# Normalising the probabilities on VectorE and splitting the input on GpSimd in a local-attention layer

## The chip, the cores and the metric

The kernel runs on one core of a Trainium2 chip. A core has TensorE (PE in the profile, with PEld for its weight loads), VectorE (DVE), ScalarE (ACT), GpSimd (POOL) and the DMA queues that SyncE (SP) issues to. Every engine works through its own list of instructions in the order in which they stand; between engines, semaphores say when a result is there. The metric is the time of one execution on the device in microseconds (us); lower is better.

## The reference, cut to what matters

The whole program is one transformer block on x of 4 x 1024 x 128: a global attention of 16 heads, then a stack of two small layers, each a local attention with 8 heads of 64 and a gated MLP. Only the local attention of those two layers is touched:

```
for l in range(2):
    h = shift_token(x)
    q, k, v = split(h @ wqkv)                       # 3 x 512 columns
    q, k = l2norm(q) * qs, l2norm(k) * ksc          # per head of 64
    q, k = rotary_xpos(q, k)                        # t*cos + rotate_half(t)*sin, scaled
    sim = q . k over the own window of 64 and the one before, masked
    attn = softmax(sim);  o = attn . v              # per window of 64
    x = x + o @ wo
    ... LayerNorm, MLP ...
```

## The kernel before, in words

`add_local_attention` handles 32 tiles of 128 tokens (4 sequences of 8). Z holds x with the 128 model columns on the partitions. It is software-pipelined: all engines run `for i in ROUNDS`, and in one round each engine works on several tiles that are at different stages. The order inside a round is the order in which the calls stand in each engine's loop; nothing else schedules it.

What a tile t goes through, with the line numbers of the profile:

- `split_tile` (L1264, L1266): Z's 128x128 tile is rounded to fp32r (`zt` half 0), and the rest is taken as Z minus that (`zt` half 1). So three matmuls give nearly fp32 accuracy. It runs five rounds ahead; `zt` has two buffers, so it waits for `v_ready` of the tile two before.
- `project_qk`, `project_v` on PE (L1054 to L1056), copies by ACT (L1183, L1207).
- `turn_cos` on DVE (L1276) and `turn_sin` on GpSimd (L1372, L1373, two multiplications of 128x512 from SBUF) make the two terms of the rotation; `rotate` on DVE (L1296) adds them. `turn_sin` of a tile waits for `turned`, which is `rotate` of the tile before, since `t2` has one buffer.
- `squares` (L1286, L1289), then `normalise_k` on DVE (L1304) scales the rotated k by its norm. PE then transposes q and k (L1119), ACT copies them (L1216, L1223).
- `scores(e, t)` on PE (L1086, L1090) for the even heads (e = 0) and the odd heads (e = 1); `maxima(e, t)` on DVE: a TENSOR_REDUCE from PSUM (L1311) and a tiny TENSOR_TENSOR of 128x4 (L1315) whose two inputs lie in SBUF. It gives `nm`, on which ACT's exponentials `exps(e, t)` wait (L1172).
- ACT's exponentials leave `pb` and the row sums; `reciprocal(e, t)` on DVE (L1321); `normalise(e, t)` multiplies `pb` by it: one TENSOR_TENSOR of 128x512 (L1360), on GpSimd before the change.
- `turn_probs` on PE (L1106), copies (L1232), `outputs` (L1137), `product` (L1146) and `add_to_z` on DVE (L1329). Every fourth tile `carry_halo` (L1336, DVE) copies the last window of kT.

The code of all this is below.

Of the kernel before, what the change touches and what calls it, by code (L numbers as in the profile page):

```python
# [5 lines left out]
F32 = mybir.dt.float32  # L6
F32R = mybir.dt.float32r
BF16 = mybir.dt.bfloat16
ALU = mybir.AluOpType
# [4 lines left out]
P = 128  # L14
# [15 lines left out]
@contextmanager  # L30
def semaphores(nc, suffix=""):

    held = []

    def sem(name):
        held.append(nc.alloc_semaphore(name=name + suffix))
        return held[-1]
    yield sem
    nc.clear_and_free_semaphores(held)
    nc.all_engine_barrier()  # L40
# [926 lines left out]
def add_local_attention(nc, m, layer):  # L967
# [7 lines left out]
    NP = LH // 2  # L975
    HALO = WIN
    ROUNDS = range(-5, NT + 2)
    with ExitStack() as ctx:
        sb = lambda n, s, d=F32: ctx.enter_context(nc.sbuf_tensor(f"{n}_l{layer}", s, d))
        ps = lambda n, s=(P, CH): ctx.enter_context(nc.psum_tensor(f"{n}_l{layer}", list(s), F32))  # L980
        sem = ctx.enter_context(semaphores(nc, f"_l{layer}"))
        w = m.layers[layer]
        wh, wl, wo, tab = w.wh, w.wl, w.wo, w.tab
        zt = sb("zt", [P, 2, 2, P], F32R)
# [4 lines left out]
        ss = sb("ss", [P, 2 * LH])  # L989
        lg = sb("lg", [P, 2 * LH])  # L990
        r = sb("r", [P, X, 2 * LH])
        qT = sb("qT", [P, NP, P])
        kT = sb("kT", [P, NP, HALO + X * P])
        v = sb("v", [P, X, CH])
        vs = sb("vs", [P, X, CH])
        pb = sb("pb", [P, 2, NP, P])
# [3 lines left out]
        rs = sb("rs", [P, 2, NP])  # L1000
# [3 lines left out]
        s_ps = ps("s_ps", (P, 2, CH))  # L1004
        v_ps, ta_ps, tb_ps, o_ps = ps("v_ps"), ps("ta_ps"), ps("tb_ps"), ps("o_ps")

        ready = sem("lready")
        zt_hi, zt_ready = sem("zt_hi"), sem("zt_ready")
        qk_ready, qk_copied, sq_ready, summed, ss_ready, lg_ready, r_ready = (
            sem("qk_ready"), sem("qk_copied"), sem("sq_ready"), sem("summed"), sem("ss_ready"), sem("lg_ready"), sem("r_ready"))  # L1010
# [1 line left out]
        v_ready, v_copied = sem("v_ready"), sem("v_copied")  # L1012
# [7 lines left out]
        rs_ready = [sem(f"rs{e}_ready") for e in range(2)]  # L1020
        pn_ready = [sem(f"pn{e}_ready") for e in range(2)]
# [5 lines left out]
        def zoff(t):  # L1027

            return (t // TILES) * ZW + P * (t % TILES)
# [6 lines left out]
        def real(t):  # L1036
            return 0 <= t < NT

        @block.sync
        def _(sp):  # L1040
            sp.wait_ge(ready, 1)
            for t in range(NT):
                x = t % X
                sp.wait_ge(v_copied, t + 1)
                if t >= 3:
                    sp.wait_ge(o_ready, t - 2)
                sp.dma_start(vs[64:P, x, :], v[0:64, x, :]).then_inc(v_shifted[x], 16)
                if t < NT - 1:
                    sp.dma_start(vs[0:64, (x + 1) % X, :], v[64:P, x, :]).then_inc(v_shifted[x], 16)
# [205 lines left out]

        @block.vector
        def _(dve):
            def split_tile(t):
                if not real(t):
                    return  # L1260
                if t >= 2:
                    dve.wait_ge(v_ready, t - 1)
                z = m.Z[:, zoff(t):zoff(t) + P]
                dve.tensor_copy(zt[:, t % 2, 0, :], z).then_inc(zt_hi, 1)  # L1264
                dve.wait_ge(zt_hi, t + 1)
                dve.tensor_tensor(zt[:, t % 2, 1, :], z, zt[:, t % 2, 0, :].bitcast(F32), ALU.subtract).then_inc(zt_ready, 1)  # L1266

            def turn_cos(t):

                if not real(t):  # L1270
                    return
                dve.wait_ge(qk_copied, t + 1)
                if t >= 2:
                    dve.wait_ge(tq_ready, t - 1)
                    dve.wait_ge(tk_ready, t - 1)
                dve.tensor_tensor(t1[:, t % 2, :, :].rearrange("p n (h d) -> p n h d", d=LD),  # L1276
                                  qk[:, t % 2, :, :].rearrange("p n (h d) -> p n h d", d=LD),
                                  table(0, t % TILES, slice(0, LD)), ALU.mult).then_inc(cos_done, 1)

            def squares(t):  # L1280
                if not real(t):
                    return
                dve.wait_ge(sq_ready, t + 1)
                if t >= 1:
                    dve.wait_ge(lg_ready, t)
                dve.tensor_reduce(ss[:, :], sq[:, :, :].rearrange("p n (h d) -> p (n h) d", d=LD), AX.X, ALU.add)\  # L1286
                   .then_inc(summed, 1)
                dve.wait_ge(summed, t + 1)
                dve.tensor_scalar(ss[:, :], ss[:, :], 1e-24, None, ALU.max).then_inc(ss_ready, 1)  # L1289

            def rotate(t):
                if not real(t):
                    return
                dve.wait_ge(cos_done, t + 1)
                dve.wait_ge(sin_done, t + 1)
                dve.tensor_tensor(t1[:, t % 2, :, :], t1[:, t % 2, :, :], t2[:, :, :], ALU.add).then_inc(turned, 1)  # L1296

            def normalise_k(t):
                if not real(t):
                    return  # L1300
                dve.wait_ge(turned, t + 1)
                dve.wait_ge(r_ready, t + 1)
                k = t1[:, t % 2, 1, :].rearrange("p (h d) -> p h d", d=LD)
                dve.tensor_tensor(k, k, r[:, t % X, LH:2 * LH].unsqueeze(2).broadcast_to([P, LH, LD]), ALU.mult)\  # L1304
                   .then_inc(rot_ready, 1)

            def maxima(e, t):
                if not real(t):
                    return
                dve.wait_ge(s_ready[e], t + 1)  # L1310
                dve.tensor_reduce(mx[:, e, :], s_ps[:, e, :].rearrange("p (q w) -> p q w", q=NP), AX.X, ALU.max,  # L1311
                                  negate=True).then_inc(mx_done[e], 1)
                dve.wait_ge(mx_done[e], t + 1)
                rq = r[:, t % X, 0:LH].rearrange("p (q a) -> p a q", a=2)[:, e, :]
                dve.tensor_tensor(nm[:, e, :], mx[:, e, :], rq, ALU.mult).then_inc(nm_ready[e], 1)  # L1315

            def reciprocal(e, t):
                if not real(t):
                    return
                dve.wait_ge(exp_done[e], t + 1)  # L1320
                dve.reciprocal(rs[:, e, :], sums[:, e, :]).then_inc(rs_ready[e], 1)  # L1321

            def add_to_z(t):
                if not real(t):
                    return
                dve.wait_ge(wo_ready, t + 1)
                for rows, o in ((slice(0, 64), 0), (slice(64, P), 1)):
                    z = m.Z[rows, zoff(t) + o:zoff(t) + o + P]
                    ins = dve.tensor_tensor(z, z, o_ps[rows, 0:P], ALU.add)  # L1329
                ins.then_inc(z_done, 1)  # L1330

            def carry_halo(t):

                if real(t) and t % X == X - 1 and t < NT - 1:
                    dve.wait_ge(kT_ready, t + 1)
                    dve.tensor_copy(kT[:, :, 0:HALO], kT[:, :, X * P:X * P + HALO]).then_inc(halo, 1)  # L1336

            dve.memset(vs[0:64, 0, :], 0.0)
            dve.memset(kT[:, :, 0:HALO], 0.0).then_inc(ready, 1)
            for i in ROUNDS:  # L1340
                squares(i + 2)
                turn_cos(i + 2)
                reciprocal(1, i)
                split_tile(i + 5)
                maxima(0, i + 1)
                carry_halo(i + 1)
                rotate(i + 2)
                add_to_z(i - 1)
                maxima(1, i + 1)
                reciprocal(0, i + 1)  # L1350
                normalise_k(i + 2)

        @block.gpsimd
        def _(pool):
            def normalise(e, t):
                if not real(t):
                    return
                pool.wait_ge(rs_ready[e], t + 1)
                p = pb[:, e, :, :]
                pool.tensor_tensor(p, p, rs[:, e, :].unsqueeze(2).broadcast_to([P, NP, P]), ALU.mult).then_inc(pn_ready[e], 1)  # L1360

            def turn_sin(t):

                if not real(t):
                    return
                pool.wait_ge(qk_copied, t + 1)
                if t >= 1:
                    pool.wait_ge(turned, t)
                q = qk[:, t % 2, :, :].rearrange("p n (h d) -> p n h d", d=LD)
                o = t2[:, :, :].rearrange("p n (h d) -> p n h d", d=LD)  # L1370
                lo, hi = slice(0, LD // 2), slice(LD // 2, LD)
                pool.tensor_tensor(o[:, :, :, lo], q[:, :, :, hi], table(1, t % TILES, lo), ALU.mult)  # L1372
                pool.tensor_tensor(o[:, :, :, hi], q[:, :, :, lo], table(1, t % TILES, hi), ALU.mult).then_inc(sin_done, 1)  # L1373

            for i in ROUNDS:
                turn_sin(i + 2)
                normalise(0, i)
                normalise(1, i)


def add_mlp(nc, m, layer, out=None):
# [233 lines left out]
```

## Time and profile before

| | |
|---|---|
| time, median of 3 runs | 2202.36 us (2201.33 to 2204.0) |
| the profiled execution's own time | 2201.29 us |
| its span | 2199.5 us |
| busy PE / DVE / ACT / POOL | 93% / 71% / 72% / 38% |
| first local attention | from about 1393 to about 1699 us of the span |
| second local attention | from about 1795 to about 2101 us |

The busy shares are of the whole span, of which more than half is the global attention. What the change is worth is read inside the two stretches of local attention. There a row of the timeline says: start, duration, engine, line, operation, output from inputs with their shapes; in brackets how long the engine was idle before it and what ended that. Two instructions of one engine overlap in the records by some hundredths of a microsecond, since the next begins to be handled before the last has drained.

### The profile page before, as it was taken

What the parts mean: (1) busy time and instruction counts of PE and PEld (TensorE: products, weight loads), DVE (VectorE), ACT (ScalarE), POOL (GpSimd) and SP (SyncE); (2) the same over time, 40 slices, a digit from 0 to 9 for tenths busy, and PEclk for the clock granted to TensorE, in tenths of its full rate; (3) what the DMA queues carried; (4) which work ended last, traced back from release to release, by engine and by line L of the source; (5) the groups of instructions that cost most, each with busy time, mean ns of one, the idle gap of its engine ahead of it and who ended that gap; (6) DMA issues with size and microseconds to landing.
All of it is one profiled execution on the core that took longest, in us unless ns stands there. A gap on an engine that the chain in (4) does not pass through costs nothing. (4 is left out here: it accounts for less than half of the span.)

```text
span 2199.5 us, 41188 instructions
## 1 busy us (share of the span) xinstructions
PE 2036.7 (93%) x15377; PEld 1561.4 (71%) x15441; DVE 1570.0 (71%) x2761; ACT 1582.8 (72%) x3975; POOL 841.2 (38%) x623
## 2 busy tenths in 40 slices
PE   5699999999999999999999996599998889999978
PEld 3477777777777777777777772477776457777735
DVE  3666666666666666666666663599996569999947
ACT  2477767676776767677776765699998439999952
POOL 1533333333333333333333332455554115555520
PEclk9799999999999999999999997799999899999989
DMA  5000001100011000011100003011110001111101
GB/s 187 21 13 16 16 16 28 24 17 15 11 20 30 18 16 15 15 23 23 18 16 16 20 22 113 17 33 31 31 30 18 1 15 25 31 31 31 28 1 39
DMA packets 96794, 59.88 MB, mean 27 GB/s; under 512 B 71267, under 2 KB 79885, under 8 KB 96021
## 3 DMA queue, kind: packets, MB, share of 16 engines
q1 hardware_dynamic: 96596, 57.25, 10.9%
q8 instruction: 124, 2.03, 0.5%
q14 instruction: 74, 0.60, 0.1%
HBM read 34.16 MB, written 6.55 MB: 19 GB/s over the span
## 5 line engine op out<-in xcount | busy, mean ns | idle before, releaser
L723 ACT ACTIVATE p32A<-scA,nm 128x896 f32<-128x896 f32 (+3 forms) x257 | 245.3, 954 | 257.3 <-DVE nm L813 256.5
L875 POOL TENSOR_TENSOR qh<-qf,zero 128x512 fp32r<-128x512 f32 x130 | 135.1, 1039 | 583.7 <-DVE qf L785 583.7
L811 DVE TENSOR_TENSOR scA<-scA,nat 128x128 f32<-128x128 f32 x257 | 77.0, 300 | 302.6 <-PE scA L538 302.6
L813 DVE TENSOR_REDUCE nm<-scA 128x1 f32<-128x896 f32 (+3 forms) x257 | 263.3, 1025 | 8.8
L737 ACT ACTIVATE ptA<-turned 128x512 f32<-128x512 f32 (+3 forms) x512 | 245.0, 513 | 14.4 <-PE turned L575 14.0
L575 PE MATMUL turned<-ident,p32A 128*128 128x128 f32 x1664 | 247.8, 278 | 0.0
L1172 ACT ACTIVATE pb_l<-s_ps_l,nm_l,r_l 128x128 f32<-128x128 f32 x512 | 228.5, 468 | 13.2 <-DVE nm_l L1315 11.8
L883 POOL TENSOR_TENSOR ot<-oh,rb 64x1024 f32<-64x1024 f32 x65 | 154.7, 2380 | 215.6 <-DMA rb<-denominators 215.5
L575 PEld LDWEIGHTS turned<-ident,p32A 128*128 128x128 f32 x1664 | 186.5, 140 | 67.8 <-issue 65.3
L587 PE MATMUL po<-ptA,v 128*64 128x256 f32 (+1 forms) x1804 | 230.1, 365 | 0.0
L1360 POOL TENSOR_TENSOR pb_l<-pb_l,rs_l 128x512 f32<-128x512 f32 x128 | 160.3, 1252 | 128.8 <-DVE rs_l L1321 128.8
L536 PE MATMUL scA<-kh,qh 128*128 128x512 f32 (+3 forms) x514 | 195.4, 380 | 1.6 <-ACT p32A L723 1.6
L537 PE MATMUL scA<-kl,qh 128*128 128x512 f32 (+3 forms) x514 | 184.4, 359 | 0.0
L538 PE MATMUL scA<-kh,ql 128*128 128x512 f32 (+3 forms) x514 | 184.1, 358 | 0.0
L587 PEld LDWEIGHTS po<-ptA,v 128*64 128x64 f32 x1804 | 143.6, 137 | 48.7 <-issue 0.4
L877 POOL TENSOR_TENSOR ql<-qf,qh 128x512 fp32r<-128x512 f32 x130 | 167.7, 1290 | 10.2
L1372 POOL TENSOR_TENSOR t_l<-qk_l,tab_of 128x512 f32<-128x512 f32 x64 | 83.2, 1300 | 222.5 <-DVE t_l L1296 152.0
L1090 PE MATMUL s_ps_l<-kT_l,qT_l 64*64 64x128 f32 x2048 | 142.6, 279 | 23.8 <-issue 19.6
L800 DVE TENSOR_TENSOR oh<-oh,po 64x512 f32<-64x512 f32 x129 | 89.1, 691 | 90.3 <-ACT oh L743 90.3
L723 ACT ACTIVATE p32B<-scB,nm 128x128 f32<-128x128 f32 (+3 forms) x257 | 135.1, 526 | 1.6
L1090 PEld LDWEIGHTS s_ps_l<-kT_l,qT_l 64*64 64x64 f32 x2048 | 111.0, 135 | 35.4 <-issue 35.4
L813 DVE TENSOR_REDUCE nm<-scB 128x1 f32<-128x128 f32 (+3 forms) x257 | 126.1, 491 | 8.8
(202 smaller groups left out, 5441.8 us busy)
## 6 DMA issues: line engine op xcount, KB each, us to landing
rb<-denominators SPq DMA_DIRECT2D x64, 256.0 KB, 4.0
vs_l<-v_l SPq DMA_DIRECT2D x126, 128.0 KB, 2.3
split_weights<-whl SPq DMA_DIRECT2D x2, 2048.0 KB, 7.0
wts<-split_weights SPq DMA_DIRECT2D x10, 384.0 KB, 4.1
X<-in_xT_dram SPq DMA_DIRECT2D x1, 2048.0 KB
tab_of<-in_rot_dram SPq DMA_DIRECT2D x2, 1024.0 KB
out_dram<-X SPq DMA_DIRECT2D x8, 256.0 KB, 2.0
w<-in_qkv_dram SPq DMA_DIRECT2D x1, 1536.0 KB, 7.4
```

The lines of the kernel that those rows point to most:

```text
L536: pe.matmul(out, w_hi, x_hi, start=True, stop=False)
L537: pe.matmul(out, w_hi, x_lo, start=False, stop=False)
L538: return pe.matmul(out, w_lo, x_hi, start=False, stop=True)
L575: mm = pe.transpose(turned[l][:, P * (at + j - j0):P * (at + j - j0) + P], src[:, P * j:P * j + P], m.ident[:, :])
L587: mm = pe.matmul(po[half, to], v[r][:, j, h, :], pt[b][:, j, cols], start=(j < 2), stop=(j >= t), skip_group_check=True)
L723: act.activation(p32[s][u % 2][:, 0:w], sc[s][:, 0:w], ACT.Exp, bias=nm[:, s, u % 2:u % 2 + 1], accum_out=den[:, e, t:t + 1]).then_inc(exp ...
L737: act.activation(half_block(pt, t, j0, j1), src, ACT.Copy).then_inc(pt_ready, 1)
L813: dve.tensor_reduce(nm[:, s, u % 2:u % 2 + 1], sc[s][:, 0:w], AX.X, ALU.max, negate=True).then_inc(mx_ready[s], 1)
L877: pool.tensor_tensor(ql[qs][:, x], qf[:, 1 - c, :], qh[qs][:, x].bitcast(F32), ALU.subtract).then_inc(ql_ready, 1)
L1090: mm = pe.matmul(s_ps[64 * win:64 * win + 64, e, P * q:P * q + P], qT[rows, q, 64 * win:64 * win + 64], kT[rows, q, P * x + 64 * win:P * x ...
L1172: ins = act.activation(pb[:, e, q, :], s_ps[:, e, P * q:P * q + P], ACT.Exp, bias=nm[:, e, q:q + 1], scale=r[:, t % X, h:h + 1], accum_out ...
L1360: pool.tensor_tensor(p, p, rs[:, e, :].unsqueeze(2).broadcast_to([P, NP, P]), ALU.mult).then_inc(pn_ready[e], 1)
```

## The change

Two pieces of work swap engines. `split_tile` goes from DVE to GpSimd; there the rounding copy becomes an addition of a column of zeros (`zero`, new, set once by a MEMSET). `normalise` goes from GpSimd to DVE: `normalise(1, i)` takes the place in DVE's round where `split_tile` stood, and `normalise(0, i + 1)` is put behind `reciprocal(0, i + 1)`, ahead of `normalise_k`. GpSimd's round is now `turn_sin(i + 2)` and `split_tile(i + 5)`.

```
@@ add_local_attention @@
+        zero = sb("zero", [P, 1])
...
-        ready = sem("lready")
+        ready, zeroed = sem("lready"), sem("zeroed")
...
         @block.vector
-            def split_tile(t):
-                ...
-                if t >= 2:
-                    dve.wait_ge(v_ready, t - 1)
-                z = m.Z[:, zoff(t):zoff(t) + P]
-                dve.tensor_copy(zt[:, t % 2, 0, :], z).then_inc(zt_hi, 1)
-                dve.wait_ge(zt_hi, t + 1)
-                dve.tensor_tensor(zt[:, t % 2, 1, :], z, zt[:, t % 2, 0, :].bitcast(F32), ALU.subtract).then_inc(zt_ready, 1)
...
+            def normalise(e, t):
+                ...
+                dve.wait_ge(rs_ready[e], t + 1)
+                p = pb[:, e, :, :]
+                dve.tensor_tensor(p, p, rs[:, e, :].unsqueeze(2).broadcast_to([P, NP, P]), ALU.mult).then_inc(pn_ready[e], 1)
...
                 reciprocal(1, i)
-                split_tile(i + 5)
+                normalise(1, i)
                 maxima(0, i + 1)
                 carry_halo(i + 1)
                 rotate(i + 2)
                 add_to_z(i - 1)
                 maxima(1, i + 1)
                 reciprocal(0, i + 1)
+                normalise(0, i + 1)
                 normalise_k(i + 2)

         @block.gpsimd
-            def normalise(e, t):
-                ...
-                pool.wait_ge(rs_ready[e], t + 1)
-                p = pb[:, e, :, :]
-                pool.tensor_tensor(p, p, rs[:, e, :].unsqueeze(2).broadcast_to([P, NP, P]), ALU.mult).then_inc(pn_ready[e], 1)
+            def split_tile(t):
+                ...
+                if t >= 2:
+                    pool.wait_ge(v_ready, t - 1)
+                z = m.Z[:, zoff(t):zoff(t) + P]
+                pool.tensor_tensor(zt[:, t % 2, 0, :], z, zero[:, :].broadcast_to([P, P]), ALU.add).then_inc(zt_hi, 1)
+                pool.wait_ge(zt_hi, t + 1)
+                pool.tensor_tensor(zt[:, t % 2, 1, :], z, zt[:, t % 2, 0, :].bitcast(F32), ALU.subtract).then_inc(zt_ready, 1)
...
+            pool.memset(zero[:, :], 0.0).then_inc(zeroed, 1)
+            pool.wait_ge(zeroed, 1)
             for i in ROUNDS:
                 turn_sin(i + 2)
-                normalise(0, i)
-                normalise(1, i)
+                split_tile(i + 5)
```

DVE's row from the odd heads' reciprocal to `normalise_k`, in a round in the middle of a layer, before:

```order
L1321 RECIPROCAL rs_l<-sums_l 128x4
L1264 CAST zt_l<-Z 128x128
L1266 TENSOR_TENSOR zt_l<-Z,zt_l 128x128
L1311 TENSOR_REDUCE mx_l<-s_ps_l 128x4
L1315 TENSOR_TENSOR nm_l<-mx_l,r_l 128x4
L1296 TENSOR_TENSOR t_l<-t_l 128x1024
L1329 TENSOR_TENSOR Z<-Z,o_ps_l 64x128 x2
L1311 TENSOR_REDUCE mx_l<-s_ps_l 128x4
L1315 TENSOR_TENSOR nm_l<-mx_l,r_l 128x4
L1321 RECIPROCAL rs_l<-sums_l 128x4
L1304 TENSOR_TENSOR t_l<-t_l,r_l 128x512
```

and the same stretch now (the lines have moved by a few: L1312 is the reciprocal, L1302 and L1306 are `maxima`, L1287 is `rotate`, L1295 is `normalise_k`, L1319 is the new `normalise`):

```order
L1312 RECIPROCAL rs_l<-sums_l 128x4
L1319 TENSOR_TENSOR pb_l<-pb_l,rs_l 128x512
L1302 TENSOR_REDUCE mx_l<-s_ps_l 128x4
L1306 TENSOR_TENSOR nm_l<-mx_l,r_l 128x4
L1287 TENSOR_TENSOR t_l<-t_l 128x1024
L1327 TENSOR_TENSOR Z<-Z,o_ps_l 64x128 x2
L1302 TENSOR_REDUCE mx_l<-s_ps_l 128x4
L1306 TENSOR_TENSOR nm_l<-mx_l,r_l 128x4
L1312 RECIPROCAL rs_l<-sums_l 128x4
L1319 TENSOR_TENSOR pb_l<-pb_l,rs_l 128x512
L1295 TENSOR_TENSOR t_l<-t_l,r_l 128x512
```

The two instructions of the split are gone from between the reciprocal and the even heads' maxima, with one multiplication in their place; a second multiplication stands between the even heads' reciprocal and `normalise_k`.

GpSimd's round and the beginning of the next one, before:

```order
L1372 TENSOR_TENSOR t_l<-qk_l,tab_of 128x16x32
L1373 TENSOR_TENSOR t_l<-qk_l,tab_of 128x16x32
L1360 TENSOR_TENSOR pb_l<-pb_l,rs_l 128x512 x2
L1372 TENSOR_TENSOR t_l<-qk_l,tab_of 128x16x32
```

and now (L1374 and L1375 are `turn_sin`, L1360 and L1362 the split):

```order
L1360 TENSOR_TENSOR zt_l<-Z,zero_l 128x128
L1362 TENSOR_TENSOR zt_l<-Z,zt_l 128x128
L1374 TENSOR_TENSOR t_l<-qk_l,tab_of 128x16x32
L1375 TENSOR_TENSOR t_l<-qk_l,tab_of 128x16x32
L1360 TENSOR_TENSOR zt_l<-Z,zero_l 128x128
L1362 TENSOR_TENSOR zt_l<-Z,zt_l 128x128
```

`turn_sin` still leads GpSimd's round; what follows it are two instructions of 128 columns in place of two of 512.

## Rows read from the trace of the kernel before

**Rows 1.** Busy time by stretch: us, then each engine's busy us, clock, DMA.

```profile
1806.10:1843.60 37.50, 32.76 (x301) 26.55 (x304) 32.93 (x56) 31.29 (x91) 18.56 (x16) 0.86 0.13 29
1660.08:1686.88 26.80, 23.03 (x283) 18.86 (x285) 22.94 (x41) 24.02 (x76) 13.58 (x11) 1.00 0.11 26
1442.18:1660.08 217.90, 208.14 (x2357) 171.00 (x2380) 213.54 (x367) 215.25 (x626) 120.77 (x97) 1.00 0.13 31
1843.60:2061.32 217.72, 208.18 (x2357) 171.04 (x2380) 213.36 (x368) 215.21 (x626) 120.60 (x97) 1.00 0.13 31
```

**Rows 2.** Timeline of one round in mid-layer: start us, us, engine, line, operation.

```profile
1488.39 0.39 PE L1056 MATMUL v_ps_l<-wh_of,zt_l 128*128 128x512 f32 x1
...
1489.21 1.20 DVE L1286 TENSOR_REDUCE ss_l<-sq_l 128x16 f32<-128x1024 f32 x1
...
1491.33 1.09 PE L1090 MATMUL s_ps_l<-kT_l,qT_l 64*64 64x128 f32 x16 [0.25 <-issue]
...
1491.70 0.17 DVE L1321 RECIPROCAL rs_l<-sums_l 128x4 f32<-128x4 f32 x1
...
1491.95 1.04 POOL L1360 TENSOR_TENSOR pb_l<-pb_l,rs_l 128x512 f32<-128x512 f32 x1 [1.77 <-DVE rs_l L1321]
1492.02 1.12 DVE L1266 TENSOR_TENSOR zt_l<-Z,zt_l 128x128 fp32r<-128x128 f32 x1
...
1493.06 0.68 DVE L1311 TENSOR_REDUCE mx_l<-s_ps_l 128x4 f32<-128x512 f32 x1
...
1493.85 1.22 DVE L1296 TENSOR_TENSOR t_l<-t_l 128x1024 f32<-128x1024 f32 x1
...
1494.05 1.09 PE L1090 MATMUL s_ps_l<-kT_l,qT_l 64*64 64x128 f32 x16
...
1495.22 1.29 POOL L1372 TENSOR_TENSOR t_l<-qk_l,tab_of 128x512 f32<-128x512 f32 x1 [2.23 <-DVE t_l L1296]
...
1495.61 0.69 DVE L1311 TENSOR_REDUCE mx_l<-s_ps_l 128x4 f32<-128x512 f32 x1
...
1496.33 0.20 DVE L1315 TENSOR_TENSOR nm_l<-mx_l,r_l 128x4 f32<-128x4 f32 x1
1496.46 0.17 DVE L1321 RECIPROCAL rs_l<-sums_l 128x4 f32<-128x4 f32 x1
1496.47 1.30 POOL L1373 TENSOR_TENSOR t_l<-qk_l,tab_of 128x512 f32<-128x512 f32 x1
...
1496.55 1.77 DVE L1304 TENSOR_TENSOR t_l<-t_l,r_l 128x512 f32<-128x512 f32 x1
```

**Rows 3.** The same view near the layer's end, where no split runs.

```profile
1665.02 0.69 DVE L1311 TENSOR_REDUCE mx_l<-s_ps_l 128x4 f32<-128x512 f32 x1 [0.60 <-PE s_ps_l L1090]
...
1665.83 1.22 DVE L1296 TENSOR_TENSOR t_l<-t_l 128x1024 f32<-128x1024 f32 x1
...
1667.20 1.27 POOL L1372 TENSOR_TENSOR t_l<-qk_l,tab_of 128x512 f32<-128x512 f32 x1 [1.66 <-DVE t_l L1296]
...
1667.74 0.69 DVE L1311 TENSOR_REDUCE mx_l<-s_ps_l 128x4 f32<-128x512 f32 x1 [0.19 <-PE s_ps_l L1090]
...
1668.42 1.30 POOL L1373 TENSOR_TENSOR t_l<-qk_l,tab_of 128x512 f32<-128x512 f32 x1
1668.46 1.27 DVE L1315 TENSOR_TENSOR nm_l<-mx_l,r_l 128x4 f32<-128x4 f32 x1
...
1669.75 0.66 DVE L1304 TENSOR_TENSOR t_l<-t_l,r_l 128x512 f32<-128x512 f32 x1
...
1670.33 1.21 DVE L1286 TENSOR_REDUCE ss_l<-sq_l 128x16 f32<-128x1024 f32 x1
```

**Rows 4.** Groups of GpSimd instructions: count, busy us, mean ns, idle before.

```profile
L877 POOL TENSOR_TENSOR ql<-qf,qh 128x512 fp32r<-128x512 f32 x130 | 167.7, 1290 | 10.2
...
L875 POOL TENSOR_TENSOR qh<-qf,zero 128x512 fp32r<-128x512 f32 x130 | 135.1, 1039 | 583.7 <-DVE qf L785 583.7
...
L960 POOL TENSOR_TENSOR wl_of<-w,wh_of 128x1536 fp32r<-128x1536 f32 x2 | 6.8, 3424 | 5.6 <-ACT w1h_of L950 5.6
```

More of the change, by code:

```diff
@@ L1257, in _ @@
         def _(dve):
-            def split_tile(t):
-                if not real(t):
-                    return
-                if t >= 2:
-                    dve.wait_ge(v_ready, t - 1)
-                z = m.Z[:, zoff(t):zoff(t) + P]
-                dve.tensor_copy(zt[:, t % 2, 0, :], z).then_inc(zt_hi, 1)
-                dve.wait_ge(zt_hi, t + 1)
-                dve.tensor_tensor(zt[:, t % 2, 1, :], z, zt[:, t % 2, 0, :].bitcast(F32), ALU.subtract).then_inc(zt_ready, 1)
             def turn_cos(t):
@@ L1321, in reciprocal @@
                 dve.reciprocal(rs[:, e, :], sums[:, e, :]).then_inc(rs_ready[e], 1)
+            def normalise(e, t):
+                if not real(t):
+                    return
+                dve.wait_ge(rs_ready[e], t + 1)
+                p = pb[:, e, :, :]
+                dve.tensor_tensor(p, p, rs[:, e, :].unsqueeze(2).broadcast_to([P, NP, P]), ALU.mult).then_inc(pn_ready[e], 1)
             def add_to_z(t):
```

## The prediction

> **What bounds the kernel now.** First the table of busy time by stretch, cut to the local attention. In mid-layer 24 rounds take 217.90 us in the first layer and 217.72 in the second [rows 1]. The reader should see four engines' figures there: DVE 213.5, ACT 215.3, PE 208.1, POOL 120.8. Three engines look full, so the table cannot say which one sets the round, and GpSimd alone has room. (DVE's and ACT's figures count overlapping records.)
>
> Then the timeline of one round, 9.03 us long [rows 2]. I call T the start of `squares` (1489.21). No DVE row there carries an idle time. Two are far longer than their work: the split's subtraction, 1.12 us on 128 columns, ends 0.15 behind the end of a GpSimd multiplication (1491.95 + 1.04 = 1492.99), and `normalise_k` takes 1.77 us and ends 0.55 behind the second half of `turn_sin` (1496.47 + 1.30 = 1497.77); where GpSimd is idle the same instruction takes 0.66 [rows 3]. So a DVE instruction with two SBUF inputs stands still while a GpSimd instruction that came first is running. These two stalls, about 0.83 (1.12 less 0.29, an estimate with 0.29 from 0.15 of work behind the lock and the 0.14 of overhead seen in 0.69-0.55) and 1.1 us, lie on DVE's round, and DVE's round is what sets the time. The next T is L1304's end less 0.08 (1498.24).
>
> Last, the timeline near the layer's end, where there is no split left: DVE runs earlier, its wait for the odd heads' scores appears, and then the tiny L1315 takes 1.27 us, since it starts 0.04 behind L1373 [rows 3].
>
> **The change part by part.**
>
> *Split off DVE, `normalise(1)` in its place.* Before, from the reciprocal to `maxima(0)` 1493.06-1491.70 = 1.36 us pass [rows 2]. Now: reciprocal 0.17, semaphore 0.03 (1496.33 less 1495.61+0.69), one multiplication of 128x512 that holds DVE 0.58 (1670.33-1669.75, `normalise_k`, same size, also with a broadcast second input [rows 3]). Sum 0.78: **0.58 gained**, since GpSimd runs nothing at that place any more. So `maxima(0)` could start at T+3.27 instead of T+3.85. What is late next: the even heads' scores end at 1491.33+1.09 = T+3.21, and a waiting `maxima` starts some 0.04 behind. So PE is ready at T+3.25; the whole gain is used, and nothing beyond it could be.
>
> *`rotate` and `turn_sin`.* `rotate` follows `maxima(0)` by 0.79 and takes 1.22, so it ends at R = T+5.28 (before T+5.86). `turn_sin` starts at R+0.15, its second half at R+1.37 to R+1.40, its end is R+2.70 (1495.22, 1496.47, 1497.77 against R = 1495.07 [rows 2]). It moves with R.
>
> *`normalise(0)` added.* It needs the reciprocal (start R+1.39, 0.17+0.03 later = R+1.59), so it always comes behind the start of `turn_sin`'s second half and inherits `normalise_k`'s stall: it ends at R+2.70+0.55 = R+3.25, `normalise_k` 0.58 later. **0.58 lost.** Next T = R+2.70+0.55-0.08+0.58 = R+3.75; the round is 5.28+3.75 = 9.03: no change. Call this case A.
>
> *The edit that is not in the diff: the odd heads' `nm`.* PE's second scores end 2.72 behind the first (1494.05-1491.33), at T+5.93, and `maxima(1)` can start no sooner than T+5.97 = R+0.69. Before it started at R+0.54, and its `nm` at R+1.26 [rows 2]; there PE's result had been ready. Now `nm` starts 0.72 behind, at R+1.41, where L1373 is already running. The rows near the end show this very distance [rows 3]: R = 1665.83+1.22 = 1667.05, `maxima(1)` R+0.69, L1373 R+1.37, `nm` R+1.41, finished only at R+2.68. Then the reciprocal (R+2.61 to 2.78), `normalise(0)` from R+2.81, `normalise_k` from R+3.39, next T = R+3.97. The round is 5.28+3.97 = **9.25, 0.22 more**. Case B. ACT gets its `nm` 1.2 us later too. Its kT copy then ends near T+1.6, before PE has finished its previous matmuls, so I charge nothing for it.
>
> How many rounds: every fourth round carries the halo copy (217.90-24x9.03 = 1.2 us, 0.2 for each of 6 [rows 1]), which moves R but not PE's scores; `nm` is then at R+1.21 and slips in as it does today. Of 2x24 rounds, 36 pay 0.22: **+7.9 us**. Bounds of the term: 0 (A everywhere) and 48x0.22 = 10.6.
>
> *The split on GpSimd.* The subtraction, by the two lengths of the same operation, costs (3424-1290)/1024 = 2.08 ns a column over 0.22 us fixed, so 0.49 us for 128; the addition of zeros is 1.04 for 512 [rows 4], and at most 0.49 for 128. Together under 1 us, in a queue that loses two multiplications of 1.04 and more: room is no question. It waits for `v_ready`, which comes 2.67 behind the odd scores (1488.39+0.39+9.03 = 1497.81 against 1495.14), so at R+3.32. By then both DVE multiplications have started or `normalise_k` has just its turn; the split then runs beside `squares`, a reduction with a single input that lasts 1.21 us. The data are needed a round later. I take 0; the upper end is the rival below.
>
> *Edges.* Near the end two rounds a layer hold `turn_sin` but no split. The three intervals before the last `normalise_k` take 26.80 us [rows 1]; two of them already run as case B with `normalise` on GpSimd, and 9.25 each would save about 0.3 a layer. The last tile's multiplication is 0.66 instead of 1.04: 0.35 a layer. At the start, GpSimd splits while DVE clears buffers; a later first tile could cost up to one GpSimd multiplication, 1.04, while the splits of the fill no longer stand in DVE's queue. The fill stretch is 37.50 us where four rounds and a halo copy would be 36.3 [rows 1]; I take -0.5, bounds -1.2 and +1.0 a layer. Sum of edges: 2x(-0.3-0.35-0.5) = **-2.3 us**, bounds -3.7 and +0.7. The new MEMSET of one column falls in GpSimd's idle start and is covered by the same bound.
>
> *Sum.* 7.9-2.3 = +5.6 on the profiled 2201.29 (span 2199.5 and 1.8 around it) is 2206.9; the median of the runs shown is 1.1 above that execution, so **2208 us**. For B alone I expect 2203 to 2213.
>
> **The rivals.**
>
> *A, the trade is even (chance 0.22).* `nm` wins the race for its place because `maxima(1)` comes 0.1 us earlier than I work out. For it: the margin is 0.01 to 0.04 us. Against it: the same distance of R+1.41 loses in [rows 3]. Time: 2202.4-2.3 = 2200, within 2198 to 2203.
>
> *The split slips in between DVE's two multiplications (0.17).* The addition is released at about R+3.35, inside `normalise(0)` (R+2.81 to R+3.47), and `normalise_k` is handled from R+3.39. If the one that has waited longest gets the port, `normalise_k` is held for the addition's 0.3 to 0.49, on DVE's round: 36x0.4 = +14, so 2222. For it: nearest in time to it, L1315 at R+1.26 does get its turn ahead of the L1373 that follows L1372 at once. Against it: the 0.22 fixed part of a GpSimd instruction makes its real claim come about 0.2 behind its start, when `normalise_k` has begun. The Trainium skill, page "SBUF — State Buffer", section "Who interferes with whom", says that issue order, not the shape of the operations, decides who is blocked. By that rule the addition would go first and the time be 2222.
>
> *Faster: the edges give more and the middle nothing (0.13).* Place: the fill of each layer. In the second layer it is 1.2 us over the steady pace at a granted clock of 0.86 [rows 1]. If the middle runs as A, the splits no longer hold DVE up in the fill and PE's clock is full there, the fill drops to 36.3 and the tail by 0.65: 2x(-1.2-0.65) = -3.7, and the removal of stalls elsewhere in the fill could double it: 2195 to 2199, centre 2197. It decides if the fill stretch shrinks by 1.5 us or more with mid-layer rounds at 9.03. Against a larger gain: PE has 208.1 of 217.9 us busy, so even without any stall a round could lose at most 0.4.
>
> *Not what it says (0.03).* GpSimd late with a split, so that PE waits for it: two buffers and a whole round of lead speak against it. The remaining 0.45 is B, 2208.
>
> **How the numbers follow.** What a measurement of this kernel can tell from no change is about 0.2%, 4.4 us: below 2198.0 is faster, above 2206.8 slower. B falls slower in about two thirds of its weight (0.30), the slipping split and the late split wholly (0.20); A is same with 0.21 and B with 0.15; the faster rival gives faster in 0.11 of its 0.13, A 0.01. Faster 0.12, same 0.38, slower 0.50. The range: A's lower end with part of the faster rival, 2198, up to the slipping split in most rounds, 2223.
>
> **What would show it.** In mid-layer, rounds of 9.25 us with every fourth one different; L1306 (`nm`, odd heads) about 1.27 us long in three rounds of four; `normalise(0)` 0.66 in those and about 1.5 in the fourth; `normalise(1)` 0.66 always; `maxima(0)` with next to no idle time; the split's two instructions of 0.5 us beside `squares`. A is right if L1306 stays at 0.2 and `normalise(0)` ends 0.55 behind `turn_sin`. The slipping split shows as a `normalise_k` of 1 us or more behind an unstalled `normalise(0)`. I am wrong altogether if DVE shows idle time in mid-layer, or the round falls below 9.0.

## The result, and the profile after

The changed kernel takes 2224.7 us in the median of 4 runs (2219.8 to 2229.2) against 2202.7 for the kernel before (2201.3 to 2204.0): a ratio of 1.010, 95% interval 1.0071 to 1.0128. It is slower, by about 22 us where 6 were forecast, and it lies 1.7 us above the stated range of 2198 to 2223. The profiled execution took 2220.68 us with a span of 2218.9, 19.4 us more than before.

Busy time by stretch, for 24 rounds in the middle of each layer, six of them with the halo copy (the first window runs from the start of the sixth `squares` to that of the thirtieth, the second from just before the fifth to the twenty-ninth; columns as in [rows 1]):

```profile
1443.38:1669.00 225.62, 213.74 (x2376) 170.55 (x2376) 217.91 (x368) 213.37 (x625) 90.32 (x96) 1.00 0.13 30
1845.97:2072.57 226.60, 213.91 (x2376) 170.73 (x2376) 219.07 (x367) 213.79 (x627) 90.94 (x98) 1.00 0.13 30
```

Before, such 24 rounds took 217.9 and 217.7 us [rows 1]. (From `squares` to `squares`, the second layer's 24 rounds take 226.4 us.) GpSimd has 30 us less to do in each layer and the 24 rounds together are 8 to 9 us longer. Taken apart by the starts of `squares` (fill from the first memset of a layer up to the fifth, drain from the twenty-ninth on), the two local attentions together gave: the fill +1.6 us, the 48 middle rounds +16.4 (452.0 for 435.6), the drain +1.1. That is 19.1 of the 19.4.

The middle rounds come in a few lengths. Of 36 rounds without the halo copy 27 last 9.55 to 9.63 us and 9 last 9.09 to 9.11; of the 12 with it 11 last 9.26 to 9.28 and one 9.84. Before, it was 9.01 to 9.04 and 9.21 or 9.22 in every one. The groups of DVE instructions in the first layer's middle (count, busy us, mean ns, idle before them):

```profile
L1319 DVE TENSOR_TENSOR pb_l<-pb_l,rs_l 128x512 f32<-128x512 f32 x48 | 44.4, 925 | 1.6
L1302 DVE TENSOR_REDUCE mx_l<-s_ps_l 128x4 f32<-128x512 f32 x48 | 33.0, 688 | 3.0 <-PE s_ps_l L1091 2.3
...
L1306 DVE TENSOR_TENSOR nm_l<-mx_l,r_l 128x4 f32<-128x4 f32 x48 | 21.9, 455 | 1.6
L1295 DVE TENSOR_TENSOR t_l<-t_l,r_l 128x512 f32<-128x512 f32 x25 | 19.7, 786 | 0.0
```

The smallest instruction of the list, `nm` of 128x4 (L1306), has a mean of 455 ns where its work is 160. `normalise_k` (L1295) has a mean of 786 where 680 is its unstalled length. DVE is hardly ever idle, as the last column shows.

Two rounds that stand one behind the other, from the timeline (start us, us, engine, line, operation). First one in which `nm` of the odd heads is quick, then one in which it is not:

```profile
1491.00 1.21 DVE L1277 TENSOR_REDUCE ss_l<-sq_l 128x16 f32<-128x1024 f32 x1
...
1495.11 1.23 DVE L1287 TENSOR_TENSOR t_l<-t_l 128x1024 f32<-128x1024 f32 x1
...
1496.48 1.28 POOL L1374 TENSOR_TENSOR t_l<-qk_l,tab_of 128x512 f32<-128x512 f32 x1 [5.08 <-DVE t_l L1287]
1496.98 0.69 DVE L1302 TENSOR_REDUCE mx_l<-s_ps_l 128x4 f32<-128x512 f32 x1 [0.15 <-PE s_ps_l L1091]
1497.70 0.16 DVE L1306 TENSOR_TENSOR nm_l<-mx_l,r_l 128x4 f32<-128x4 f32 x1
1497.71 1.32 POOL L1375 TENSOR_TENSOR t_l<-qk_l,tab_of 128x512 f32<-128x512 f32 x1
...
1497.99 1.58 DVE L1319 TENSOR_TENSOR pb_l<-pb_l,rs_l 128x512 f32<-128x512 f32 x1
1499.50 0.68 DVE L1295 TENSOR_TENSOR t_l<-t_l,r_l 128x512 f32<-128x512 f32 x1
1499.69 0.75 POOL L1360 TENSOR_TENSOR zt_l<-Z,zero_l 128x128 fp32r<-128x128 f32 x1 [0.66 <-PE v_ps_l L1057]
1500.10 1.21 DVE L1277 TENSOR_REDUCE ss_l<-sq_l 128x16 f32<-128x1024 f32 x1
...
1503.41 0.68 DVE L1302 TENSOR_REDUCE mx_l<-s_ps_l 128x4 f32<-128x512 f32 x1
...
1504.21 1.23 DVE L1287 TENSOR_TENSOR t_l<-t_l 128x1024 f32<-128x1024 f32 x1
...
1506.81 1.30 POOL L1375 TENSOR_TENSOR t_l<-qk_l,tab_of 128x512 f32<-128x512 f32 x1
1506.81 1.32 DVE L1306 TENSOR_TENSOR nm_l<-mx_l,r_l 128x4 f32<-128x4 f32 x1
...
1508.25 0.69 DVE L1319 TENSOR_TENSOR pb_l<-pb_l,rs_l 128x512 f32<-128x512 f32 x1
...
1508.79 0.41 POOL L1360 TENSOR_TENSOR zt_l<-Z,zero_l 128x128 fp32r<-128x128 f32 x1 [0.67 <-PE v_ps_l L1057]
1508.86 0.89 DVE L1295 TENSOR_TENSOR t_l<-t_l,r_l 128x512 f32<-128x512 f32 x1
...
1509.67 1.20 DVE L1277 TENSOR_REDUCE ss_l<-sq_l 128x16 f32<-128x1024 f32 x1
```

The reader should see a race that is nearly a tie. In the first round `nm` starts 0.01 ahead of the second half of `turn_sin` (L1375) and takes 0.16. In the second both start at 1506.81 and it takes 1.32. The first round is 9.10 long, the second 9.57. The recorded starts do not always name the winner: over the 48 middle rounds `nm` is lost (1.30 to 1.32 us) in 26, in 13 of them 0.01 or 0.02 behind and in 13 level or 0.01 ahead; in the nine short rounds it is quick, also level or 0.01 ahead. (The 27th long round, 9.63, and the halo round of 9.84 are others: `rotate` comes 0.35 late there, `nm` wins, and the slip described next costs its part.) In the second round shown there is one more thing: the split's addition (L1360, 0.41) starts 0.07 before `normalise_k` (L1295), which then takes 0.89 and not 0.68. In the first it starts behind it, and is itself the one that waits (0.75). Before, `nm` started 0.14 ahead [rows 2].

### The profile page after: what moved, and what is told of

The parts are those of the page before. It is cut to its first block and busy times, and to the rows that moved or that the text cites. A ratio compares the mean times of both kernels' runs of the same rounds, so it can differ in the third digit from the quotient of the medians.

```text
span 2218.9 us, 41254 instructions
## 1 busy us (share of the span) xinstructions
PE 2054.1 (93%) x15441; PEld 1562.4 (70%) x15441; DVE 1588.3 (72%) x2761; ACT 1582.5 (71%) x3975; POOL 766.0 (35%) x625
## 3 DMA queue, kind: packets, MB, share of 16 engines
q1 hardware_dynamic: 96596, 57.25, 10.9%
## 5 line engine op out<-in xcount | busy, mean ns | idle before, releaser
L737 ACT ACTIVATE ptA<-turned 128x512 f32<-128x512 f32 (+3 forms) x512 | 245.5, 514 | 14.3 <-PE turned L575 14.3
L575 PEld LDWEIGHTS turned<-ident,p32A 128*128 128x128 f32 x1664 | 186.4, 140 | 67.8 <-issue 65.3
L1374 POOL TENSOR_TENSOR t_l<-qk_l,tab_of 128x512 f32<-128x512 f32 x64 | 82.7, 1292 | 297.1 <-DVE t_l L1287 297.1
L1319 DVE TENSOR_TENSOR pb_l<-pb_l,rs_l 128x512 f32<-128x512 f32 x128 | 112.7, 880 | 4.4
```

What stands on the lines that cost most here:

```text
L575: mm = pe.transpose(turned[l][:, P * (at + j - j0):P * (at + j - j0) + P], src[:, P * j:P * j + P], m.ident[:, :])
L737: act.activation(half_block(pt, t, j0, j1), src, ACT.Copy).then_inc(pt_ready, 1)
```

## The experiments

Theory 1 (race): the rounds lose because `nm` of the odd heads comes behind the second half of `turn_sin`, and the split's addition then slips in ahead of `normalise_k`. Theory 2 (load): the swap gives DVE more work, and DVE sets the round. Every kernel was timed against the kernel before on its own chip. The chips differ by some us (before: 2202.7, 2199.3, 2200.5 and 2211.2), so times are compared by their ratios. But a ratio takes in the whole program: in the 13 profiles the first local attention begins anywhere from 1388.3 to 1402.2 us, before any of the edits can act. So where two ratios lie close, the lengths of the rounds say more.

| run | ratio to before | 95% interval | median us | middle rounds without halo copy |
|---|---|---|---|---|
| changed kernel | 1.010 | 1.0071 to 1.0128 | 2224.7 | 9.56 (27 of 36), 9.10 (9) |
| split after `normalise_k` | 1.0085 | 1.0070 to 1.0100 | 2216.6 | 9.35 (30), 9.10 (5), 9.44 |
| changed, no odd `nm` | 1.0027 | 1.0015 to 1.0039 | 2203.6 | 9.08 (34), 9.6 (2) |
| before, no odd `nm` | 0.9877 | 0.9860 to 0.9893 | 2170.8 | 8.61 (33), 9.8 (3) |
| changed, second sin after `normalise_k` | 0.9918 | 0.9903 to 0.9933 | 2180.4 | 8.62 to 8.70 (34) |
| normalise on DVE alone | 1.0165 | 1.0144 to 1.0186 | 2235.5 | 9.54 to 9.57 (34), 9.9 (2) |
| split on GpSimd alone | 0.9909 | 0.9888 to 0.9930 | 2179.0 | 8.56 to 8.70 |
| before, second sin after `normalise_k` | 0.9905 | 0.9883 to 0.9928 | 2179.1 | 8.61 to 8.70 |
| changed, with a useless memset | 1.0050 | 1.0030 to 1.0070 | 2211.4 | 9.10 |
| changed kernel again | 1.0103 | 1.0084 to 1.0123 | 2235.3 | 9.56 (30), 9.10 (6) |
| split alone, second sin after `normalise_k` | 0.9868 | 0.9853 to 0.9882 | 2180.9 | 8.57 to 8.70 (34) |
| memset and split after `normalise_k` | 1.0052 | 1.0037 to 1.0067 | 2222.5 | 9.10 (32), 9.35 (4) |

**The split held back.** In the changed kernel's `split_tile`:

```
                 if t >= 2:
                     pool.wait_ge(v_ready, t - 1)
+                if t >= 4:
+                    pool.wait_ge(rot_ready, t - 3)
```

> The changed kernel, with one wait more: GpSimd starts the split of a tile only when normalise_k of DVE's running round is done, so that its addition can't come between DVE's two multiplications. The theory of the lost race with the slipping split says: the rounds of 9.56 us in which the odd heads' nm takes 1.31 us fall to 9.35, normalise_k takes 0.68 in each, and the time falls by 0.21 for each of some 30 to 40 such rounds, to 2213 to 2219 us. The rival, that DVE simply has more work in the changed kernel, expects no change: 2220 to 2229.

Measured: 2216.6, ratio 1.0085. The intervals of this ratio and of the changed kernel's overlap; the trace does not leave it open. One round of it with a lost `nm`, DVE alone:

```profile
1501.98 1.21 DVE L1277 TENSOR_REDUCE ss_l<-sq_l 128x16 f32<-128x1024 f32 x1
...
1508.69 1.31 DVE L1306 TENSOR_TENSOR nm_l<-mx_l,r_l 128x4 f32<-128x4 f32 x1
...
1510.12 0.69 DVE L1319 TENSOR_TENSOR pb_l<-pb_l,rs_l 128x512 f32<-128x512 f32 x1
1510.73 0.68 DVE L1295 TENSOR_TENSOR t_l<-t_l,r_l 128x512 f32<-128x512 f32 x1
```

`normalise_k` is back at 0.68 behind an `nm` of 1.31, and the lost rounds last 9.35 in place of 9.56. The 48 middle rounds took 447.2 us against 452.0 in the changed kernel, though `nm` was lost in 30 of them here and in 26 there. So the slipping addition costs 0.21 in each lost round, and the wait of `nm` the rest, 0.25 (9.35 against 9.10).

**Without the odd heads' nm.** In both kernels `maxima(1)` ends behind its reduction, and the odd heads' exponentials wait for `mx_done[1]`, take `mx` as bias and a column of ones as scale:

```
-                act.wait_ge(nm_ready[e], t + 1)
+                act.wait_ge((nm_ready[0], mx_done[1])[e], t + 1)
-                                         bias=nm[:, e, q:q + 1], scale=r[:, t % X, h:h + 1],
+                                         bias=(nm, mx)[e][:, e, q:q + 1], scale=(ones[:, 0:1] if e else r[:, t % X, h:h + 1]),
+                if e == 1:
+                    return
                 dve.wait_ge(mx_done[e], t + 1)
```

> The changed kernel without the odd heads' nm (the small 128x4 multiplication on DVE is left out; the odd heads' exponentials take the maxima themselves and a scale of one, so the output is not the reference's). If the time was lost because this instruction comes behind the second half of turn_sin in most rounds, all mid-layer rounds now take 9.0 to 9.1 us (9.3 with the halo copy) and the time is 2200 to 2206. If it was lost because DVE has more work, only the instruction's own 0.1 us a round goes: 2214 to 2224.

> The control: the same left out of the kernel before (odd heads' nm gone, maxima and a scale of one in its place, output not the reference's). There this instruction slips in ahead of the second half of turn_sin in mid-layer, and normalise_k is held until turn_sin ends anyway: both theories expect 9.0 us rounds as before, with one or two stalls less at each layer's end: 2198 to 2203 us.

Measured: the changed kernel falls to 1.0027 of the kernel before, with nearly all middle rounds at 9.08, as theory 1 has it. The instruction's own work would have been 0.1 us a round, some 5 us in all; some 16 went, 13.0 of them in the middle rounds (439.0 us for 452.0). The control missed by far: the kernel before falls to 2170.8, where 2198 to 2203 was expected. I had held that `normalise_k` there is stalled by `turn_sin` anyway. But without `nm` it comes earlier, and wins the same race that `nm` loses:

```profile
1506.89 0.18 DVE L1324 RECIPROCAL rs_l<-sums_l 128x4 f32<-128x4 f32 x1
1506.98 0.66 DVE L1305 TENSOR_TENSOR t_l<-t_l,r_l 128x512 f32<-128x512 f32 x1
1507.02 1.78 POOL L1377 TENSOR_TENSOR t_l<-qk_l,tab_of 128x512 f32<-128x512 f32 x1
```

These are rows of the kernel before without `nm` (L1305 is `normalise_k`, L1377 the second half of `turn_sin`). `normalise_k` starts 0.04 ahead and takes 0.66; the GpSimd instruction waits instead and takes 1.78. In [rows 2] it is the other way round, 1.77 and 1.30. The round is 8.61. So the kernel before also lost 0.4 us a round to this order (its 48 middle rounds fall from 435.6 to 416.9).

**The second half of turn_sin behind normalise_k.** One wait between the two GpSimd instructions, in the changed kernel and in the one before:

```
                 pool.tensor_tensor(o[:, :, :, lo], q[:, :, :, hi], table(1, t % TILES, lo), ALU.mult)
+                if t >= 1:
+                    pool.wait_ge(rot_ready, t)
                 pool.tensor_tensor(o[:, :, :, hi], q[:, :, :, lo], table(1, t % TILES, hi), ALU.mult).then_inc(sin_done, 1)
```

> The changed kernel, with the second half of turn_sin waiting for normalise_k of the tile before. Then the odd heads' nm, normalise(0) and normalise_k run unstalled behind the first half, and the second half lies beside squares, a reduction. If the shared port decides, mid-layer rounds fall below those of both kernels, to 8.8 to 9.0 us, and the time to 2190 to 2202. If DVE's amount of work decides, the round stays at 9.3 or more and the time above 2214.

> The kernel before, with the second half of turn_sin waiting for normalise_k of the tile before (as the changed kernel had in the run with that wait, 2180). If the gain there came from the order of turn_sin against DVE alone, this one gains as much or more: 2165 to 2182. If the changed placement of the split and the normalisations helps once the race is out of the way, this one ends between that and the kernel before: 2183 to 2197, with normalise(0) on GpSimd pushed behind the second half and TensorE waiting for it.

Measured: 0.9918 and 0.9905. With this wait the changed kernel is 1.8% faster than without, and faster than the kernel before it; at 2180.4 us it is some 10 us below the range that was expected. The groups of DVE in its middle rounds:

```profile
L1319 DVE TENSOR_TENSOR pb_l<-pb_l,rs_l 128x512 f32<-128x512 f32 x51 | 35.3, 693 | 1.7
L1302 DVE TENSOR_REDUCE mx_l<-s_ps_l 128x4 f32<-128x512 f32 x50 | 34.6, 692 | 11.5 <-PE s_ps_l L1091 11.3
...
L1295 DVE TENSOR_TENSOR t_l<-t_l,r_l 128x512 f32<-128x512 f32 x25 | 17.1, 685 | 0.0
...
L1306 DVE TENSOR_TENSOR nm_l<-mx_l,r_l 128x4 f32<-128x4 f32 x50 | 8.3, 167 | 1.7
```

The stalls of these three are gone (693, 685 and 167 ns against 925, 786 and 455), and DVE, which has exactly the same instructions as in the changed kernel, now waits for TensorE. That ends theory 2 as it stood: the amount of work on DVE allows 8.7 us a round. The kernel before with the same wait reaches the same time, but there the stall only moves: `nm` (0.20) and `normalise_k` (0.66) are free, and the split's cast and subtraction are held instead, by GpSimd's two normalisations, which now follow the later second half at once:

```profile
1503.37 3.10 POOL L1360 TENSOR_TENSOR pb_l<-pb_l,rs_l 128x512 f32<-128x512 f32 x2
...
1504.58 0.97 DVE L1264 CAST zt_l<-Z 128x128 fp32r<-128x128 f32 x1
1505.59 1.03 DVE L1266 TENSOR_TENSOR zt_l<-Z,zt_l 128x128 fp32r<-128x128 f32 x1
```

Without the wait only the subtraction was held (1.12 in [rows 2]); the cast took 0.20. The 48 middle rounds take 417.1 us in the changed kernel with the wait and 416.8 in the kernel before with it. Once the second half of `turn_sin` is out of the way, the swap neither gains nor loses anything that these runs can tell.

**Each half of the change alone.** `normalise` on DVE with the split still on DVE behind `normalise(1)`; and the split on GpSimd behind both normalisations, which stay there:

```
 normalise on DVE alone, DVE's round:    reciprocal(1, i); normalise(1, i); split_tile(i + 5); maxima(0, i + 1); ...
                                         reciprocal(0, i + 1); normalise(0, i + 1); normalise_k(i + 2)
 split on GpSimd alone, GpSimd's round:  turn_sin(i + 2); normalise(0, i); normalise(1, i); split_tile(i + 5)
```

> Half of the change: normalise moves to DVE, the split stays on DVE behind normalise(1). Both theories expect a slower kernel; the lock theory says how: the split, no longer stalled, costs DVE 0.5 us, so R (the end of rotate) falls where it was before, the odd heads' nm wins its place in every round (0.2 us long), normalise(0) stands behind turn_sin, and the round is 9.6 us. 48 rounds at 0.6 more than before: 2225 to 2235 us.

> The other half: the split moves to GpSimd, behind both normalisations, which stay there. DVE has 1.3 us less to do in a round. If DVE's amount of work decided, the round would fall to the other engines' 8.7 and the time to 2185 or less. By the lock theory maxima(0) waits for PE, the odd heads' nm or normalise_k still stands behind turn_sin, and the split now stands between rotate and turn_sin: rounds of 8.8 to 9.15 us, 2190 to 2206.

Measured: 1.0165 and 0.9909. The normalisation on DVE is the half that costs: rounds of 9.56 where 9.6 was worked out (the time lies 0.5 us above the range given), with `nm` at 0.2 and `normalise(0)` at 1.65 behind `turn_sin`. The split on GpSimd is the half that helps, more than I expected of it (2179 against 2190 to 2206). Here theory 2 was nearer: with 1.3 us less on DVE the round falls to the level of the others. The rows say why I missed it:

```profile
1511.35 1.21 DVE L1287 TENSOR_TENSOR t_l<-t_l 128x1024 f32<-128x1024 f32 x1
1511.49 1.39 POOL L1360 TENSOR_TENSOR zt_l<-Z,zt_l 128x128 fp32r<-128x128 f32 x1
...
1512.85 1.27 POOL L1372 TENSOR_TENSOR t_l<-qk_l,tab_of 128x512 f32<-128x512 f32 x1
...
1513.97 0.16 DVE L1306 TENSOR_TENSOR nm_l<-mx_l,r_l 128x4 f32<-128x4 f32 x1
...
1514.08 1.28 POOL L1373 TENSOR_TENSOR t_l<-qk_l,tab_of 128x512 f32<-128x512 f32 x1
1514.15 1.76 DVE L1295 TENSOR_TENSOR t_l<-t_l,r_l 128x512 f32<-128x512 f32 x1
```

The end of the split (L1360) waits for `rotate` (L1287, end 1512.56), so `turn_sin` (L1372) starts 0.29 behind `rotate` and not 0.15; its second half comes 0.1 later, and `nm`, which starts 1.41 behind `rotate` as in [rows 3], is ahead of it by 0.11. I had seen that the split might stand before `turn_sin`, and had not worked out that this turns the race. `normalise_k` is stalled as before (1.76), and in the rounds without halo copy that costs nothing now, since `maxima(0)` waits for TensorE all the same (in those with it, it costs 0.2; see the last three runs).

**More work, less time.** In the changed kernel a memset whose result nobody reads:

```
                 maxima(0, i + 1)
+                if real(i + 1):
+                    dve.memset(idle[:, :], 0.0)        # 128 x 64
                 carry_halo(i + 1)
```

> The changed kernel with a useless memset of 128x64 on DVE between maxima(0) and rotate, in each round, some 0.1 us long. It delays rotate and so turn_sin, but not TensorE's scores, as the halo copy does in every fourth round. If the race of the odd heads' nm against the second half of turn_sin is what costs the time, more work makes the kernel faster: nm wins in each round, no round takes 9.56 us, the rounds are 9.2, and the time is 2204 to 2214. If work on DVE is what costs, it gets slower by 48 times 0.1: 2225 to 2233.

Measured: 2211.4, ratio 1.0050 (1.0030 to 1.0070), where the changed kernel has 1.010. DVE has one instruction more in each round and all 36 middle rounds without halo copy last 9.10 or 9.11. The timeline of one:

```profile
1506.84 0.11 DVE L1346 MEMSET idle_l<- 128x64 f32 x1
1506.87 1.16 DVE L1288 TENSOR_TENSOR t_l<-t_l 128x1024 f32<-128x1024 f32 x1
...
1508.67 0.69 DVE L1303 TENSOR_REDUCE mx_l<-s_ps_l 128x4 f32<-128x512 f32 x1 [0.15 <-PE s_ps_l L1092]
1509.39 0.16 DVE L1307 TENSOR_TENSOR nm_l<-mx_l,r_l 128x4 f32<-128x4 f32 x1
1509.40 1.32 POOL L1378 TENSOR_TENSOR t_l<-qk_l,tab_of 128x512 f32<-128x512 f32 x1
```

The memset moved much less than the 0.1 us that was expected of it. `rotate` (L1288) starts 0.07 later behind `squares` than in the changed kernel, but takes 1.16 and not 1.23, and the first half of `turn_sin` starts later by about 0.01 in the mean (5.483 behind `squares` for 5.475 in the lost rounds). With this `nm` is quick in each round, with a recorded start 0.00 or 0.01 ahead. More work and less time is the cleanest sign that a race, and not the load, makes 9.10 into 9.56: the 48 middle rounds take 439.1 us, as they do without `nm` (439.0), against 452.0. That the shift of 0.01 is what decides is not shown; it is only what the records have. The intervals of the two ratios end at 1.0070 and begin at 1.0071, and the lengths of the rounds decide.

**The last three.** The changed kernel again; the split alone with the wait inside `turn_sin`; and the memset together with the split held back (the edits are those above).

> The changed kernel itself, on the same chip as the two below: 2219 to 2230 us, with the spread of several us that comes from how often the odd heads' nm loses.

> The split alone on GpSimd (2179 by itself), and the second half of turn_sin waiting for normalise_k (2179 and 2180 with the two other placements). If all three stand at a floor of TensorE and ScalarE, 8.6 to 8.7 us a round, the two together bring nothing more: 2174 to 2183. If each took away a stall of its own, the sum is 2160 or less. If GpSimd, which then holds turn_sin, both normalisations and the split, becomes late, it is above 2185.

> The changed kernel with the useless memset (nm wins) and with the split held until normalise_k is done (nothing slips in). By my account of the loss all rounds are then 9.10, with the halo copy 9.3, and the time is what the swap costs without the race: 2202 to 2209, some 2 to 4 below the run with the memset alone.

Measured: the changed kernel has 1.0103 again; its time in us lies above what I wrote since this chip is slower for the kernel before too. The split with the wait has 0.9868, 1.3% below the kernel before on its chip. That it is the best version is not shown: the kernel before is slower by 8 to 12 us on this chip than on the others, and in us the version with the wait in the changed kernel (2180.4) and in the kernel before (2179.1) stand level with it (2180.9), with 417.1, 416.8 and 417.1 us for the 48 middle rounds. Against the split alone it gains in the halo rounds (8.79 for 9.02), 3.1 us in all over both layers' middles. That is the floor that was expected, not the sum of two gains, and by the profile it is TensorE's. In 23 middle rounds (columns as in [rows 1]):

```profile
1446.15:1645.83 199.68, 199.68 (x2278) 163.83 (x2277) 153.89 (x305) 198.96 (x599) 149.13 (x138) 1.00 0.14 32
```

PE is busy for the whole of the stretch, DVE for 153.9 of 199.7 us. The third missed: holding the split back brings nothing on top of the memset (1.0052 for 1.0050). The reason stands in the traces: where `nm` wins, the addition starts behind `normalise_k` anyway, so there was nothing to take away. And `nm` did not win everywhere: it was lost in 4 rounds of 36, with a recorded start 0.00 to 0.02 ahead. Nor is 1.005, 11 us, the 2 to 4 that the rounds of 9.10 explain (48 x 0.07 = 3.4). Between the profiles of the kernel with the memset and of the kernel before, 10.9 us apart, the middle rounds make 3.5. Fill and drain together make 4.1 (190.4 for 186.4), and 3.1 lie ahead of the first local attention, where the swap does nothing. How much of the fill and drain is the swap and how much chance stays open: they took 189.0 and 193.3 us in the two profiles of the changed kernel, and TensorE's granted clock in the fill is not full (0.86 in [rows 1]).

## Why the prediction was wrong, point by point

- **What bounds the kernel: right.** DVE's round with its stalls behind GpSimd set the time. In the kernel before, the wait inside `turn_sin` took 1.1 us of stall from `normalise_k`, gave 0.8 back to the split's cast, and 0.95% of the time went. The prediction's bound for a round without stalls, at most 0.4 to gain, held: 9.03 became 8.62.
- **The first swap, 0.58 gained and `maxima(0)` at T+3.27: right, 0.04 too small.** Measured T+3.31 (L1302 at 1503.41 against L1277 at 1500.10). A normalisation holds DVE 0.61, not 0.58.
- **Case A, a round of 9.03: mis-sized by 0.07.** Measured 9.10 in the nine rounds where `nm` won; two normalisations at 0.61 and a slightly later `rotate` (T+5.34 for T+5.28) make it up.
- **The lost race, `nm` at R+1.41 and finished 1.27 later: right in kind.** Measured R+1.37, 1.31 long. I took it as lost in all 36 rounds without halo copy, as if it stood a clear 0.04 behind. It was lost in 26 of them, a near tie (in a second profile of the same kernel it was lost in 29). That the halo rounds would win was right.
- **The round of case B, 9.25, with the slip of the split put at 0: this is the step that failed.** Without the split it is 9.35 (0.10 from the same small terms, as the last rounds of a layer and the run with the split held back show). With it it is 9.56. I had put the slip of the addition ahead of `normalise_k` aside as a rival with a chance of 0.17, on the argument that a GpSimd instruction makes its claim 0.2 behind its start. The rows decide against that argument: the addition starts 0.07 ahead and goes first. The Trainium skill, page "SBUF — State Buffer", section "Who interferes with whom", has this outcome in its rule that issue order decides who is blocked, and in both rounds shown the trace agrees: 0.07 ahead it goes first, 0.19 behind it waits. The rival's price of 0.4 was twice too high, 0.21 was measured. That its time of 2222 came near is luck: its middle, 36 rounds at 0.62 (+22.3), was 5.9 too long, and its edges, the same -2.3 as in the sum, 5.0 too short.
- **The sum of the middle, +7.9: measured +16.4.** 27 x 0.53 + 9 x 0.07 + 11 x 0.05 + one halo round with 0.6 is 16.1. Of the 14.3 in the 27 long rounds, 5.7 are the slip.
- **The edges, -2.3: measured +2.7, the wrong sign.** The drain is 0.55 a layer longer instead of 0.65 shorter. I read the 26.80 us of [rows 1] by the starts of `normalise_k`, and there two intervals are 9.67 and 9.11, which 9.25 each would shorten by 0.3. But the 9.67 holds a shift of `normalise_k` inside its round, from T+7.53 to T+7.99. Between starts of `squares` the same two rounds take 8.57 and 9.11, so that 9.25 each costs 0.8 a layer: this sign was wrong before anything was measured. They became 9.36 and 9.32. What follows the last `squares` did get shorter, by 0.5 for the 0.35 forecast. The fill was -0.7 in one layer and +2.3 in the other.
- **The chances.** Slower had 0.50 and was right. From 2208 to 2224.7 it is 16.8 us: 8.5 in the middle, 5.0 at the edges, and 3.0 because the median of the four executions lies 4.1 above the profiled one, where I had added 1.1; the profiled execution itself, 2220.7, lies inside the range. The range's upper end held the slip in most rounds, but nothing for the edges or for that spread.

## What to carry to other kernels

Where two engines hold each other up, as DVE and GpSimd do here, count for each instruction where it starts against the partner's, and not only how much work each engine has. Here the half of the change that gave DVE less to do gained 0.9%, the other half cost 1.7%, and one wait that let the second half of `turn_sin` start only beside the reduction of `squares` gained 1.8% in the changed kernel and 1.0% in the one before, to the same time. Where a margin in the working is a few hundredths of a microsecond, carry both outcomes through the sum, with all that follows from each. A cheap probe for such a race is a useless instruction that shifts it: if more work makes the kernel faster, it is not the amount of work that costs.

## What the runs showed of the hardware

- A multiplication of 128x4 on DVE, 0.16 us of work, took 1.27 us when it started 0.04 us behind a GpSimd multiplication of 128x512, both of its inputs being in SBUF [rows 3], and 0.16 to 0.21 when it started 0.09 or more ahead. In all profiles a recorded start 0.01 or more behind meant a long one (up to 1.33 us); level or up to 0.02 ahead it was long in some rounds and quick in others. In all profiles the reductions (0.67 to 0.69 and 1.20 to 1.22 us) and the additions with one input in PSUM (two in 0.57 to 0.59) were never lengthened beside GpSimd.
- A waiting instruction does get in between two of the partner's that follow at once: the `nm` of 0.20 us ahead of the second half of `turn_sin` [rows 2], and on the other side the split's addition between two DVE multiplications 0.61 apart.
- In the kernel before without the odd heads' `nm` the small TENSOR_SCALAR of 128x16 on DVE (in `squares`, L1290) took 1.02 us beside a GpSimd multiplication that had started 0.04 ahead, instead of 0.17 in the same place of the kernel before.
- On GpSimd the addition of a broadcast column over 128x128 takes 0.40 us and the subtraction of two tiles 0.45, unstalled; the estimate from longer ones had been at most 0.49 for each.
